# A decoder layer on one core: the weighted sum of the first batch one quad nearer to its scores, and a memory layout that follows the stages

## The chip, the cores and the metric

The kernel runs on one core of a Trainium2 chip. The metric is the device time of one execution in microseconds, the median of several timed runs. All data are float32. The engines are TensorE (PE; its weight loads are shown as PEld), VectorE (DVE), ScalarE (ACT), GpSimd (POOL) and SyncE (SP), which here only issues the transfers.

## The reference

The input x has 4 batches of 1024 tokens with 256 channels, and every batch has 77 context rows of 192 channels. Three sub-layers follow each other, each on the layer-normalised x and each with a residual:

```
q, k, v = split_heads(x @ wq.T / wk.T / wv.T, 16)          # head width 16
diff_sq  = max(|q|^2 + |k|^2 - 2 q.k, 0)
denom    = max((1 - |q|^2) * (1 - |k|^2), 1e-6)
distance = arccosh(max(1 + 2 * diff_sq / denom, 1))
x = x + (softmax(-distance) @ v) @ wo.T                    # self-attention, 1024 x 1024 per head

scores = (x @ Wq) . (ctx @ Wk) / 8                         # 16 heads of width 64, 77 keys
x = x + (softmax(scores) @ (ctx @ Wv)) @ Wo + bo           # cross-attention

e = argmax(mean_over_tokens(x) @ Wr + br)                  # one of 8 experts for a batch
x = x + relu(x @ W1[e] + b1[e]) @ W2[e] + b2[e]
```

## The kernel before, in words

**Preamble, once.** The kernel folds Wq with the keys, and the values with Wo, for all four batches: M (256 channels by 16 heads times 77 keys) replaces Wq and the keys, N (1232 rows of 256) replaces the values and Wo. Both are made in 24 chunks, in the order M, N, N, eight times. TensorE multiplies (L1150 for M, L1140 for N), VectorE scales and copies M chunks to a stage in on-chip memory (L1070), ScalarE copies N chunks (L483), and SyncE stores each stage to memory (L331 for M, L326 for N). There are 12 stages, so chunk 12 and those behind it wait until the store of the chunk 12 places earlier has landed. When all copies are made TensorE goes on to the transposes of the first batch (L1178). Before the first batch's q and k are turned (L522, L744), ScalarE and VectorE wait for every store. A stage of M holds, for each of its 128 partitions, 4 batches by 308 columns. The tensor in memory, `m_dram`, is laid out by batch, channel and column. Each batch loads its M (L347) and its N (L348 to L351) early, and TensorE first reads M in the cross-attention (L1403).

**The self-attention stage, once per batch.** A quad is four heads, 512 queries and 128 keys. A batch has 64 quads. Eight quads in a row, over the 8 key tiles, share four heads and one half of the queries and add into one accumulator, bank 6 of the matmul memory; so there are 8 groups of 8 quads. This text numbers quads from 0, and calls the pieces of quad q:

- scores(q): 8 matmuls of TensorE (L1314) into four banks;
- square(q): ScalarE squares the first bank (L541), or the first two banks when q divided by 4 leaves 3;
- z(q): VectorE clamps the second bank (L900) and the banks three and four (L902) and squares the second one (L907). When q divided by 4 leaves 3 only L902 is left, a light quad; the others are heavy. GpSimd squares the pair (L423);
- root(q): one square root of ScalarE over all four banks (L549);
- sum(q): 4 matmuls of TensorE (L1331), the weighted sum of the values. The first quad of a group has four more matmuls ahead of them (L1327), which start the accumulator anew;
- copy-out: when the last sum of a group is there, VectorE transposes the accumulator out of bank 6 (L786), later takes a reciprocal (L790), scales (L795) and, every second group, transposes back (L804).

**Order.** Each engine runs its own list. TensorE: for step q, scores(q), then `weigh` for the quads that `sums_behind(q, b)` names, which is quad q - 4 in the first batch (`LAG = 4`), then what stands beside. Batches 1 to 3 take sums in pairs, and also run the expert layer of the batch before beside the quads. ScalarE: square(q), then root(q - 2) (`RLAG = 2`). VectorE: z(q), then the piece of copying out that belongs to q - LAG. GpSimd: its squares in turn, and four normalisations (L415) at quads 49 to 52. What is waited for: scores(q) waits for square(q - 1), L900 of q - 1 and L902 of q - 2; sum(q) waits for root(q); L1327 waits for the copy-out of the group before. The quads rotate through 5 buffers (`NBUF`).

## Time and profile before

| | us |
|---|---|
| median of 3 runs (1387.86 to 1389.5) | 1388.78 |
| the profiled execution | 1392.22 |
| its span | 1390.4 |
| TensorE busy | 1336.3 (96%) |
| VectorE busy | 1029.1 (74%) |
| ScalarE busy | 865.9 (62%) |
| GpSimd busy | 619.4 (45%) |

The preamble and the first batch's projections end about 95 us after the start, and the first batch's 64 quads lie between 95 and 268 us. A row of a timeline has the start, the duration, the engine, the line, the operation with its tiles, and in brackets how long the engine had been idle ahead of it and what ended that. Durations of neighbours on one engine overlap by about 0.1 us, so a cadence is read from start to start.

### The profile page before, as it was taken

The page shows a single profiled execution, that of the slowest core. Times are in us where ns is not written, and L with a number is a line of the kernel's source. Part 1 is how long each engine was busy: PE and PEld are TensorE (multiplying, and loading weights), DVE is VectorE, ACT ScalarE, POOL GpSimd, SP SyncE. Part 2 cuts the span into 40 slices and gives each one's busy share as a digit, 9 for nine tenths or more (in the row PEclk, how much of TensorE's full clock was granted, in tenths as well). Part 3 has the DMA queues.
Part 4 walks back from the last instruction along what each step waited for, and adds up shares of the span by engine and source line. Part 5 has one row for each costly group of instructions (what it writes and reads, how often), then busy time and mean ns, then how long its engine had stood idle before and what let it go on. Part 6 is the DMA issues. An engine that isn't in the chain of part 4 may idle for free.

```text
span 1390.4 us, 27743 instructions
## 1 busy us (share of the span) xinstructions
PE 1336.3 (96%) x11656; PEld 667.7 (48%) x11656; DVE 1029.1 (74%) x1572; ACT 865.9 (62%) x904; POOL 619.4 (45%) x334
## 2 busy tenths in 40 slices
PE   7889999899999999999999999999999999999989
PEld 5662112377742233377662233268772223258737
DVE  1368999778768878777867878877868888967621
ACT  4539998733458888832448888843338888853310
POOL 1108988500148777700128877810107876920010
PEclk9999999999999999999999999999999999999989
DMA  6740000000220000010040000010040000000020
GB/s 173 240 156 1 2 1 1 2 1 0 67 73 2 2 2 17 2 46 1 0 139 1 2 2 16 2 47 0 1 138 2 2 2 17 2 17 1 1 65 31
DMA packets 38569, 44.48 MB, mean 32 GB/s; under 512 B 5633, under 2 KB 35545, under 8 KB 38425
## 3 DMA queue, kind: packets, MB, share of 16 engines
q1 hardware_dynamic: 38425, 42.48, 9.5%
q8 instruction: 101, 1.65, 0.5%
q14 instruction: 43, 0.35, 0.1%
HBM read 28.18 MB, written 14.29 MB: 31 GB/s over the span
## 4 chain that ended last, share of the span: by engine, by line
PE 80%; POOL 6%; DVE 5%; ACT 4%; issue 4%; DMA 1%; ACTq 0%; SPq 0%; POOLq 0%; DVEq 0%
PE PS L1314 14%; PE PS L1331 11%; PE PS L1440 10%; PE PS L1403 9%; PE PS L1253 8%; PE PS L1280 8%; POOL arena_t L423 4%; PE PS L1191 4%; PE PS L1426 2%; PE PS L1235 2%; ACT arena_t L541 2%; PE PS L1327 2%; PE PS L1220 2%; PE PS L1200 2%; POOL arena_w L415 2%
## 5 line engine op out<-in xcount | busy, mean ns | idle before, releaser
L423 POOL TENSOR_TENSOR arena_t<-arena_t 128x1024 f32<-128x1024 f32 x256 | 556.4, 2179 | 293.7 <-DVE arena_t L902 291.6
L549 ACT ACTIVATE arena_t<-arena_t 128x2048 f32<-128x2048 f32 x256 | 487.9, 1909 | 1.2 <-POOL arena_t L423 0.7
L902 DVE TENSOR_SCALAR arena_t<-PS 128x1024 f32<-128x1024 f32 x256 | 311.3, 1216 | 17.2 <-PE PS L1314 17.1
L1314 PE MATMUL PS<-kq 18*64 18x512 f32 (+1 forms) x4032 | 286.1, 614 | 21.4 <-ACT arena_t L541 17.0
L541 ACT ACTIVATE arena_t<-PS 128x512 f32<-128x512 f32 (+1 forms) x256 | 181.0, 707 | 125.0 <-PE PS L1314 121.4
L1331 PE MATMUL PS<-arena_t,v_aug 128*32 128x512 f32 x2048 | 252.9, 598 | 2.8 <-ACT arena_t L549 2.8
L900 DVE TENSOR_SCALAR arena_t<-PS 128x512 f32<-128x512 f32 x192 | 131.8, 687 | 86.0 <-PE PS L1314 84.6
L1314 PEld LDWEIGHTS PS<-kq 18*64 18x64 f32 (+1 forms) x4032 | 61.2, 131 | 208.1 <-issue 112.3
L399 POOL MEMSET arena_a<- 128x3328 f32 (+1 forms) x8 | 14.7, 1833 | 308.5 <-PE PS L1440 253.5
L1440 PE MATMUL PS<-arena_m,arena_a 128*128 128x256 f32 (+1 forms) x640 | 144.8, 380 | 0.4
L1403 PE MATMUL PS<-arena_m,x_xT 128*128 128x308 f32 x512 | 141.5, 424 | 2.5 <-DVE arena_t L968 2.5
L608 ACT ACTIVATE arena_a<-PS 128x512 f32<-128x512 f32 (+1 forms) x96 | 46.1, 524 | 153.9 <-PE PS L1426 153.8
L1331 PEld LDWEIGHTS PS<-arena_t,v_aug 128*32 128x32 f32 x2048 | 54.1, 109 | 177.0 <-issue 117.6
L907 DVE TENSOR_TENSOR arena_t<-arena_t 128x512 f32<-128x512 f32 x192 | 137.0, 713 | 0.0
L1440 PEld LDWEIGHTS PS<-arena_m,arena_a 128*128 128x128 f32 (+1 forms) x640 | 119.0, 190 | 17.3 <-ACT arena_a L608 1.9
L1253 PE MATMUL PS<-x_xT,arena_w 128*32 128x512 f32 (+1 forms) x760 | 123.6, 603 | 3.9 <-DMA arena_w<-in_L_ffn_W_dram 3.9
L1280 PE MATMUL PS<-arena_w,arena_a 128*32 128x256 f32 (+1 forms) x1664 | 121.6, 381 | 0.0
L1403 PEld LDWEIGHTS PS<-arena_m,x_xT 128*128 128x128 f32 x512 | 95.1, 190 | 36.5 <-DVE arena_t L968 4.3
L1280 PEld LDWEIGHTS PS<-arena_w,arena_a 128*32 128x32 f32 (+1 forms) x1664 | 69.7, 116 | 68.9 <-issue 39.9
L614 ACT ACTIVATE arena_t<-arena_t 128x1232 f32<-128x1232 f32 x32 | 39.4, 1231 | 61.9 <-DVE arena_t L968 61.8
L1253 PEld LDWEIGHTS PS<-x_xT,arena_w 128*32 128x32 f32 (+1 forms) x760 | 34.6, 120 | 86.3 <-issue 77.6
L975 DVE TENSOR_REDUCE psumr<-arena_t 128x16 f32<-128x1232 f32 x32 | 45.7, 1428 | 31.4 <-ACT arena_t L614 31.4
(118 smaller groups left out, 1246.5 us busy)
## 6 DMA issues: line engine op xcount, KB each, us to landing
arena_m<-m_cols_dram SPq DMA_DIRECT2D x4, 1232.0 KB
arena_m<-n_rows_dram SPq DMA_DIRECT2D x4, 1152.0 KB
arena_w<-in_L_ffn_W_dram SPq DMA_DIRECT2D x4, 1024.0 KB, 8.8
arena_w<-in_L_ffn_W_dram SPq DMA_DIRECT2D x4, 896.0 KB, 4.7
m_cols_dram<-kq SPq DMA_DIRECT2D x4, 616.0 KB, 7.7
n_rows_dram<-kq SPq DMA_DIRECT2D x8, 308.0 KB
m_cols_dram<-arena_t SPq DMA_DIRECT2D x4, 616.0 KB, 8.0
n_rows_dram<-arena_t SPq DMA_DIRECT2D x8, 308.0 KB
```

What stands on the lines that cost most here:

```text
L423: pool.tensor_tensor(zt, zt, zt, ALU.mult).then_inc(sem["z_sq_pair"], 1)
L541: act.activation(root[:, q % NBUF, 0:n * QW], PS[:, 0:n, :].rearrange("p j q -> p (j q)"), ACT.Square, bias=1.0).then_inc(sem["squared"], 1)
L549: act.activation(root[:, q % NBUF, :], root[:, q % NBUF, :], ACT.Sqrt, bias=-1.0).then_inc(sem["rooted"], 1)
L900: dve.tensor_scalar(z_second, PS[:, 1, :], 0.0, 1.0, ALU.max, ALU.add).then_inc(sem["z_second"], 1)
L902: dve.tensor_scalar(root[:, q % NBUF, 2 * QW:4 * QW], PS[:, pair_bank(q):pair_bank(q) + 2, :].rearrange("p j q -> p (j q)"), 0.0, 1.0, ALU ...
L907: dve.tensor_tensor(z_second, z_second, z_second, ALU.mult).then_inc(sem["z_sq_second"], 1)
L1253: mm = pe.matmul(bank[j * n:(j + 1) * n, :], W1_sb[:, c, ft * P + j * n:ft * P + (j + 1) * n], xT[:, c, half * 512:(half + 1) * 512], star ...
L1280: last = pe.matmul(place[j * n:(j + 1) * n, :], hT[:, f, t * P + j * n:t * P + (j + 1) * n], W2_sb[:, f, :], start=(f == 0), stop=(f == FT ...
L1314: mm = pe.matmul(PS[keys:keys + n, bank, :], kT[j * S:j * S + NF, g, kt * P + keys:kt * P + keys + n], qT[j * S:j * S + NF, g, qh * QW:(qh ...
L1331: mm = pe.matmul(acc[j * S:(j + 1) * S, :], v_aug[:, kt, 4 * g + j, :], root[:, q % NBUF, j * QW:(j + 1) * QW], start=False, stop=(kt == T ...
L1403: last = pe.matmul(PS[:, i, 0:4 * NK], xT[:, c, t * P:(t + 1) * P], Mb[:, c, 4 * i * NK:4 * (i + 1) * NK], start=(c == 0), stop=(c == CT - 1))
L1440: last = pe.matmul(x_place(t), pT[0:n, t % 2, k, :], Nb[0:n, k, :], start=(k == 0), stop=(k == PT - 1))
```

## The change

In the first batch the sum stands three quads behind the scores instead of four, and the copy-out on VectorE moves with it. The other batches keep their order. `m_dram` is now laid out as the stages are, by chunk, partition, batch and column: a stage is stored as 128 runs of 4928 bytes instead of 512 runs of 1232 bytes, and a batch's M is loaded as 1024 runs of 1232 bytes instead of 256 runs of 4928 bytes.

```diff
--- before.py
+++ after.py
@@ -157,7 +157,7 @@
         b1_sb = sb("b1_sb", [P, FT])
         b2_sb = sb("b2_sb", [P, C])
         n_dram = nc.dram_tensor("n_rows_dram", (B, NKEY, C), F32, kind="Internal").ap()
-        m_dram = nc.dram_tensor("m_cols_dram", (B, C, NKEY), F32, kind="Internal").ap()
+        m_dram = nc.dram_tensor("m_cols_dram", (CT * 4, P, B, 4 * NK), F32, kind="Internal").ap()
 
         PS = ctx.enter_context(nc.psum_tensor("PS", [P, 8, 512], F32))
 
@@ -200,9 +200,15 @@
         def hidden_place(f):
             return PS[:, 6 if f == 1 else 7, :]
 
+
+        def lag(b):
+            return LAG if b else LAG - 1
+
         def sums_behind(q, b):
-            if q >= QUADS or b == 0:
-                return (q - LAG,) if q >= LAG else ()
+            if b == 0:
+                return (q - lag(b),) if lag(b) <= q < QUADS + lag(b) else ()
+            if q >= QUADS:
+                return (q - LAG,)
             return (q - LAG, q - LAG + 1) if q >= LAG and q % 2 == 0 else ()
 
         def y_slots(q):
@@ -328,8 +334,8 @@
                 else:
                     done_m += 4
                     sp.wait_ge(once["m_out"], done_m)
-                    sp.dma_start(m_dram[:, i * P:(i + 1) * P, 4 * part * NK:4 * (part + 1) * NK].rearrange("b p k -> p b k"),
-                                 m_stage[st].rearrange("p b h k -> p b (h k)")).then_inc(stage_stored[st], 16)
+                    sp.dma_start(m_dram[4 * i + part], m_stage[st].rearrange("p b h k -> p b (h k)")
+                                 ).then_inc(stage_stored[st], 16)
             for st in range(STAGES):
                 sp.wait_ge(stage_stored[st], 16 * stored_in(st, len(CHUNKS)))
 
@@ -344,7 +350,8 @@
                 after(sp, "norm", TH, b)
                 if b:
                     after(sp, "xo", T, b - 1)
-                sp.dma_start(Mb, m_dram[b].rearrange("(c p) k -> p c k", p=P)).then_inc(sem["mn_in"], 16)
+                sp.dma_start(Mb.rearrange("p c (t k) -> p (c t) k", t=4), m_dram[:, :, b, :].rearrange("t p k -> p t k")
+                             ).then_inc(sem["mn_in"], 16)
                 sp.dma_start(Nb[:, 0:PT - 1, :], n_dram[b, 0:(PT - 1) * P, :]
                              .rearrange("(i p) o -> p i o", p=P)).then_inc(sem["mn_in"], 16)
                 sp.dma_start(Nb[0:LAST - 1, PT - 1, :], n_dram[b, (PT - 1) * P:NKEY, :]).then_inc(sem["mn_in"], 16)
@@ -906,7 +913,7 @@
                             after(dve, "z_second", by_vector(q + 1), b)
                             dve.tensor_tensor(z_second, z_second, z_second, ALU.mult).then_inc(sem["z_sq_second"], 1)
 
-                        i, at = (q - LAG + 1) // T - 1, (q - LAG + 1) % T
+                        i, at = (q - lag(b) + 1) // T - 1, (q - lag(b) + 1) % T
                         if 0 <= i < LAST_SUMS:
                             if at == 0:
                                 acc_out(i)
```

TensorE at the second group of the first batch, before: two rows of sum(7), two of scores(12), the start of the accumulator, sum(8), and scores(13). `s_acc_out` is the copy-out, `s_rooted` the root, `s_squared`, `s_z_second` and `s_z_pair` are square, L900 and L902.

```order
L1331 MATMUL PS<-arena_t,v_aug 32x512 [waits s_rooted]
L1331 MATMUL PS<-arena_t,v_aug 32x512 x3
L1314 MATMUL PS<-kq 64x512 [waits s_z_pair,s_squared]
L1314 MATMUL PS<-kq 64x512 x7
L1327 MATMUL PS<-kq,Gm 32x512 [waits s_acc_out]
L1327 MATMUL PS<-kq,Gm 32x512 x3
L1331 MATMUL PS<-arena_t,v_aug 32x512 [waits s_rooted]
L1331 MATMUL PS<-arena_t,v_aug 32x512 x3
L1314 MATMUL PS<-kq 64x512 [waits s_z_pair,s_z_second,s_squared]
L1314 MATMUL PS<-kq 64x512 x7
```

The same place after the change, where lines are 7 higher: sum(7), scores(11), the start of the accumulator, sum(8), and scores(12).

```order
L1338 MATMUL PS<-arena_t,v_aug 32x512 [waits s_rooted]
L1338 MATMUL PS<-arena_t,v_aug 32x512 x3
L1321 MATMUL PS<-kq 64x512 [waits s_z_pair,s_z_second,s_squared]
L1321 MATMUL PS<-kq 64x512 x7
L1334 MATMUL PS<-kq,Gm 32x512 [waits s_acc_out]
L1334 MATMUL PS<-kq,Gm 32x512 x3
L1338 MATMUL PS<-arena_t,v_aug 32x512 [waits s_rooted]
L1338 MATMUL PS<-arena_t,v_aug 32x512 x3
L1321 MATMUL PS<-kq 64x512 [waits s_z_pair,s_squared]
L1321 MATMUL PS<-kq 64x512 x7
```

The start of the accumulator and its wait have moved ahead of scores(12), to stand behind scores(11).

VectorE at the same place, before: the heavy quad 10, the light quad 11, the copy-out, and the heavy quad 12.

```order
L900 TENSOR_SCALAR arena_t<-PS 128x512 [waits s_pv,s_scored]
L902 TENSOR_SCALAR arena_t<-PS 128x1024
L907 TENSOR_TENSOR arena_t<-arena_t 128x512 [waits s_z_second]
L902 TENSOR_SCALAR arena_t<-PS 128x1024 [waits s_pv,s_scored]
L786 STREAM_TRANSPOSE rows_of<-PS 128x512 [waits s_pv]
L900 TENSOR_SCALAR arena_t<-PS 128x512 [waits s_pv,s_scored]
L902 TENSOR_SCALAR arena_t<-PS 128x1024
L907 TENSOR_TENSOR arena_t<-arena_t 128x512 [waits s_z_second]
```

And after the change: quad 10, the copy-out, quad 11, the reciprocal, and the first rows of quad 12.

```order
L907 TENSOR_SCALAR arena_t<-PS 128x512 [waits s_pv,s_scored]
L909 TENSOR_SCALAR arena_t<-PS 128x1024
L914 TENSOR_TENSOR arena_t<-arena_t 128x512 [waits s_z_second]
L793 STREAM_TRANSPOSE rows_of<-PS 128x512 [waits s_pv]
L909 TENSOR_SCALAR arena_t<-PS 128x1024 [waits s_pv,s_scored]
L797 RECIPROCAL recip_den<-rows_of 128x16 [waits s_acc_out]
L907 TENSOR_SCALAR arena_t<-PS 128x512 [waits s_pv,s_scored]
L909 TENSOR_SCALAR arena_t<-PS 128x1024
```

The copy-out stood behind the one row of the light quad 11; it now stands behind the three rows of the heavy quad 10, ahead of quad 11.

## Rows read from the trace of the kernel before

**Rows 1.** Busy time per engine (us, instructions), clock, DMA share, GB/s; two stretches, first batch.

```profile
120.00:140.00 20.00, 17.97 (x204) 3.44 (x200) 17.97 (x23) 19.91 (x18) 17.99 (x9) 1.00 0.01 2
230.00:240.00 10.00, 9.11 (x108) 2.09 (x100) 9.25 (x13) 9.01 (x9) 10.00 (x7) 1.00 0.01 2
```

**Rows 2.** TensorE in order of time: start us, us, line, operation; boundary of a group.

```profile
130.34 1.12 PE L1314 MATMUL PS<-kq 18*64 18x512 f32 x16 [0.60 <-ACT arena_t L541]
...
146.97 1.12 PE L1314 MATMUL PS<-kq 18*64 18x512 f32 x16 [0.17 <-ACT arena_t L541]
149.68 1.12 PE L1314 MATMUL PS<-kq 18*64 18x512 f32 x16 [0.60 <-ACT arena_t L541]
150.73 1.07 PE L1327 MATMUL PS<-kq,Gm 128*32 128x512 f32 x8
151.61 1.04 PE L1331 MATMUL PS<-arena_t,v_aug 128*32 128x512 f32 x8
152.58 0.69 PE L1314 MATMUL PS<-kq 18*64 18x512 f32 x8
```

**Rows 3.** ScalarE in order of time over the same boundary, same columns.

```profile
146.29 0.62 ACT L541 ACTIVATE arena_t<-PS 128x512 f32<-128x512 f32 x1
146.77 1.94 ACT L549 ACTIVATE arena_t<-arena_t 128x2048 f32<-128x2048 f32 x1
148.57 1.06 ACT L541 ACTIVATE arena_t<-PS 128x1024 f32<-128x1024 f32 x1
149.47 1.95 ACT L549 ACTIVATE arena_t<-arena_t 128x2048 f32<-128x2048 f32 x1
151.27 0.64 ACT L541 ACTIVATE arena_t<-PS 128x512 f32<-128x512 f32 x1
```

**Rows 4.** VectorE in order of time over the same boundary.

```profile
146.00 0.68 DVE L900 TENSOR_SCALAR arena_t<-PS 128x512 f32<-128x512 f32 x1
...
148.33 1.22 DVE L902 TENSOR_SCALAR arena_t<-PS 128x1024 f32<-128x1024 f32 x1
149.47 0.71 DVE L786 STREAM_TRANSPOSE rows_of<-PS 128x512 f32<-128x512 f32 x1
150.90 0.69 DVE L900 TENSOR_SCALAR arena_t<-PS 128x512 f32<-128x512 f32 x1 [0.73 <-PE PS L1314]
```

**Rows 5.** ScalarE and then TensorE at the end of the attention stage.

```profile
264.08 3.71 ACT L549 ACTIVATE arena_t<-arena_t 128x2048 f32<-128x2048 f32 x2
...
266.05 1.06 PE L1331 MATMUL PS<-arena_t,v_aug 128*32 128x512 f32 x8 [0.73 <-ACT arena_t L549]
```

**Rows 6.** Waits of 110 to 275 us: who for whom, us in total, times, longest.

```profile
PEld PS L1327 <- DVE rows_of L786: 6.1, 7, 0.9
```

**Rows 7.** Busy time, clock, DMA share, GB/s in stretches of the preamble.

```profile
35.00:56.00 21.00, 19.82 (x168) 18.02 (x166) 12.02 (x30) 12.38 (x24) 0.00 (x0) 1.00 0.79 258
36.80:38.50 1.70, 1.70 (x18) 1.62 (x16) 0.51 (x3) 1.48 (x4) 0.00 (x0) 1.00 0.98 337
62.00:65.00 3.00, 3.00 (x11) 2.27 (x10) 0.00 (x0) 1.79 (x3) 1.85 (x2) 0.50 0.74 231
87.00:89.00 2.00, 2.00 (x21) 2.00 (x19) 2.00 (x9) 1.78 (x5) 0.00 (x0) 1.00 0.77 298
```

**Rows 8.** Waits of 35 to 61 us, same columns as before.

```profile
ACT arena_t L483 <- DMA n_rows_dram<-arena_t: 4.8, 3, 2.6
DVE arena_t L1070 <- DMA m_cols_dram<-arena_t: 3.0, 1, 3.0
```

**Rows 9.** In order of time: TensorE restarts; SyncE loads M; TensorE first reads it.

```profile
60.15 3.65 PE L1178 MATMUL PS<-ident,arena_w 128*128 128x128 f32 x16 [5.34 <-issue]
...
85.64 0.38 SPq L347 DMA_DIRECT2D arena_m<-m_cols_dram  x1
...
268.84 3.38 PE L1403 MATMUL PS<-arena_m,x_xT 128*128 128x308 f32 x12
```

## The prediction

> **What bounds the kernel now.** I read the share of busy time per engine first, in the first batch only, because both edits act there: the new order holds for batch 0 alone, and the stores of M lie in the preamble. From 120 to 140 us ScalarE is busy 19.91 of 20 us, while TensorE has 17.97, VectorE 17.97 and GpSimd 17.99 [rows 1]. So ScalarE sets the pace of the quads, and three others stand within 10% of it. In such a pipeline a later sum costs nothing by itself; what counts is which wait becomes the last.
>
> ScalarE's own pace, start to start [rows 3]: from square(18) to square(19) 2.28 us (146.29 to 148.57), and from the long square(19) to square(20) 2.70 us. A group of eight quads has six of the first and two of the second kind, 13.68 + 5.40 = 19.08 us. Between scores(12) and scores(20) the clock shows 149.68 - 130.34 = 19.34 us [rows 2]. So 0.26 us per group are lost now, and they are lost at the start of the accumulator: TensorE needs 2.90 us from scores(20) to scores(21) (149.68 to 152.58) where ScalarE would allow 2.28.
>
> VectorE's copy-out (L786) is a wait today only for a weight load, 6.1 us in 7 times [rows 6]. The matmul L1327 starts 1.05 us behind the start of its scores, thus right when the scores leave the array's entrance, and the copy-out had ended 150.73 - 150.18 = 0.55 us earlier [rows 2, 4]. That half microsecond is all the slack it has.
>
> **Part 1: the sum three quads behind.** No instruction is added or dropped. TensorE, VectorE and ScalarE do the same work. What moves is the start of the accumulator (from behind scores(8i+4) to behind scores(8i+3)) and the copy-out that it waits for (from behind the light quad 8i+3 to behind the heavy quad 8i+2).
>
> Durations for the walk, all start to start. Scores to the first reader, 1.22 us (149.68 to VectorE's 150.90) [rows 2, 4]; I use it for ScalarE too. The three VectorE rows of a heavy quad, 148.33 - 146.00 = 2.33 [rows 4]. Copy-out 0.71 [rows 4]. L1327 to sum, 0.88; sum to the next scores, 0.97; scores to what follows, 1.05 [rows 2]. Square to its following root, 0.48 [rows 3]. Root start to the start of a sum that waits for it, 266.05 - 264.08 = 1.97 [rows 5]; with a root of some 1.9 us this leaves about 0.07 from an end to the release, which I also use from VectorE to TensorE.
>
> First, any two quads. Sum(q-3) now waits for root(q-3), which ScalarE runs right ahead of square(q), and the next scores queue behind it: root, sum, scores, square, root is 1.97 + 0.97 + 1.22 + 0.48 = 4.64 us for two quads, against ScalarE's own 4.56. So the lead that TensorE had over ScalarE is gone (square(19) waits for nothing today), and scores(8i+2) will end just as ScalarE wants them.
>
> Then the boundary. Take scores(18) at 0. VectorE starts the quad at 1.22, is through its three rows at 3.55 and ends the copy-out at 4.26. L1327 starts at 4.33, sum(16) at 5.21, scores(20) at 6.18, and square(20) at 7.40. Square(18) was at 1.22. That makes 6.18 us from square(18) to square(20), where ScalarE alone needs 4.98. Behind it the six squares up to square(26) take 14.10 by ScalarE, plus twice the 0.08 of the two-quad loop (behind the light quad's long square it vanishes): 14.26. Sum for a group 20.44, against 19.34: **+1.10 us**.
>
> There are seven boundaries. At one, around 230 to 240 us, GpSimd is the bound (10.00 of 10 us, with its four normalisations) [rows 1], so a late quad waits in a queue that is there anyway; I count 0.4 for it, between 0 and 1.10. The others count in full: 6 x 1.10 + 0.4 = **+7.0 us**. At the end of the stage nothing is won: the last three sums wait for three roots in a row [rows 5], with either lag.
>
> What queues behind the new wait: TensorE's own list, that is sum(8i) and scores(8i+4), and with these all three readers. VectorE's next L902 moves back by the copy-out's 0.7 us, and the root that needs that quad comes only two quads, some 5 us, later, so this queue has room.
>
> Bounds. Per boundary, at least 0.6: if VectorE began a heavy quad 0.3 earlier and releases were 0.05 each faster. At most 1.5: if TensorE needs a new weight load after the wait and every second quad pays the loop twice. Over the batch 3.6 to 10.5.
>
> **Part 2: M in memory as its stages stand.** In the preamble ScalarE waits 4.8 us and VectorE 3.0 us for the store of a stage that is to be filled again [rows 8], and TensorE stands idle 5.34 us ahead of L1178, until ScalarE's last copy [rows 9]. This is on the path. The last copy, chunk 23, waits for the store of chunk 11, and four of the twelve stores up to there are of M. A store of 1232-byte runs moved 337 GB/s at a share of 0.98, that is 344 at full share; the load of 4928-byte runs 298 at 0.77, that is 387 [rows 7]. For 630,784 bytes, 1.83 against 1.63 us: 0.20 each, four times, **-0.8 us**. Lowest: 0, if the queue is limited by the N stores between. Highest: if an M store falls from the 258 GB/s of the whole stretch [rows 7] to 387, 2.44 - 1.63 = 0.81 each, -3.3 us. The remaining stores are later and end before ScalarE and VectorE ask for them.
>
> The Trainium skill, page "DMA: Bandwidth & Descriptors", section Specifications, has transfers from 512 bytes up as long enough for the line rate. By it 1232 bytes are as good as 4928 and this term is 0, which makes the sum +7.0 instead of +6.2. The two rates of the trace, 344 and 387, speak a little against that, but one is a store and the other a load.
>
> The loads of M become four times as many runs. The first is issued at 85.64 us and first read at 268.84 [rows 9]; at the rates above it grows from 1,261,568 bytes / 387 = 3.3 to 3.7 us, under a cover of 180 us. The later ones are issued before the quads too. Cost: nothing.
>
> **Sum.** +7.0 - 0.8 = +6.2 us. On the profiled execution, 1392.22 + 6.2 = 1398.4; that execution stands 3.4 us above the median of the timed runs, so on the median 1388.78 + 6.2 = **1395.0 us**.
>
> **The rivals.**
>
> *A: the copy-out is not the last to come.* Then moving the start of the accumulator next to the long square is a gain: TensorE needs 1.05 + 0.88 + 0.97 = 2.90 us there and ScalarE leaves 2.70, so the 0.26 lost now shrinks to about 0.07 by group, 7 x 0.19 = 1.3. With part 2: 1388.78 - 1.3 - 0.8 = 1386.7 us, not slower. It decides if the copy-out ends within 1.05 us of the start of scores(8i+3), as it does where TensorE runs ahead of ScalarE. In the walk scores(19) starts at 2.36 (square(17) at -1.06, root(15) 0.48 later, sum(15) 1.97 later, 0.97 more) and the copy-out ends 1.9 behind that. For it: TensorE is idle 0.6 us ahead of scores(20) today. Against: VectorE's order is fixed, and 2.33 us of heavy quad cannot start before its scores are there.
>
> *B: both edits are hidden.* ScalarE goes on at 19.34 per group, and the N stores alone set the drain: 1388.8 us. Against it is what rows 3 leave: no slack on ScalarE.
>
> *C: the preamble gains much more.* The drain gets 3.3 us shorter, TensorE restarts at 56.9 instead of 60.15, and its clock does not fall. Today it had fallen when TensorE came back after 5.34 us idle: granted 0.50, the lower level of 1.2 GHz, over 62 to 65 us [rows 7]. About 5.2 us of work ran at half speed, worth 2.6. Together 7.0 - 3.3 - 2.6: 1389.9 us. Against: an idle time of 2 us must be enough to keep the clock, which no row shows.
>
> *D: every quad pays.* If each of the two releases of the two-quad loop (root to sum, scores to square) costs 0.08 more than I took, 30 pairs of quads pay 0.16 each: 1395.0 + 4.8 = 1399.8 us.
>
> **How the numbers follow.** Forecast 0.62, A 0.15, B 0.08, C 0.10, D 0.05. The forecast's own range is 1391 (six boundaries at 0.9, part 2 at -3.3) to 1398 (seven at 1.3, part 2 at 0). For eight in ten I take in C and B and half of A: 1387.5 to 1399.0. A measurement of this kernel can tell about 0.2%, 2.8 us: below 1386.0 is faster, above 1391.6 slower. Faster: half of A and a little of C, 0.09. Same: the rest of A, B, most of C and the low end of the forecast, 0.21. Slower: 0.70.
>
> **What would show it.** In the profile after, L1334 (L1327 before) must be preceded by an idle TensorE, released by the copy-out, once in eight quads; 20.4 us between the scores of neighbouring groups; ScalarE idle about 1.2 us at the square behind it and busy some 94% instead of 99%. In the preamble TensorE restarts at about 59.3 us, with the clock still down. The forecast is wrong if the groups stay at 19.3 us or below, if the copy-out ends ahead of the scores' end, or if the restart comes before 58 us.

## The result and the profile after

| | before | after |
|---|---|---|
| median, us | 1388.65 (1387.86 to 1389.5) | 1408.54 (1407.66 to 1410.61) |
| ratio | | 1.0142, interval 1.0129 to 1.0154 |
| profiled execution, us | 1392.22 | 1408.88 |

The changed kernel is 19.9 us slower. The forecast was 1395.0 us, the range ended at 1399.0: the sign was right, the size and the range were wrong. The profiled execution before stood 3.6 us above its median, so between the two profiles the difference is 16.7 us.

The page of the changed kernel: its span, the busy time of four engines, and the granted clock in 40 slices.

```profile
span 1407.1 us, 27743 instructions
PE 1345.1 (96%) x11656; PEld 668.2 (47%) x11656; DVE 1037.8 (74%) x1572; ACT 867.7 (62%) x904; POOL 620.0 (44%) x334
...
PEclk9989999799999999999999999999999999999989
```

Busy times grew little (TensorE's from 1336.3 to 1345.1 us); the rest of the added time is idle time, and the clock has a gap in the eighth slice (246 to 281 us), inside the first batch's quads. Two stretches of after, as in [rows 1]: busy time of PE, PEld, DVE, ACT, POOL, then clock, DMA share, GB/s.

```profile
120.00:140.00 20.00, 17.56 (x200) 3.38 (x200) 17.84 (x23) 18.98 (x17) 16.54 (x8) 1.00 0.01 2
160.00:200.00 40.00, 33.12 (x376) 6.54 (x376) 36.27 (x45) 36.38 (x31) 32.15 (x16) 1.00 0.01 1
```

ScalarE was busy 99.6% of 120 to 140 us; now it is 94.9% there and 90.9% (36.38 of 40) over 160 to 200. The stage in numbers, taken from the timelines of TensorE; all columns from "start to start" on are us between the first matmuls that start the accumulators of neighbouring groups (L1327 before, L1334 after), and the text calls the first of these numbers the first group, and so on:

| | scores(0) at | first start at | start to start, groups 0 to 7 | first read of M at |
|---|---|---|---|---|
| before | 95.50 | 112.0 | 19.35 19.34 19.43 19.34 19.43 22.91 21.88 | 268.84 |
| after | 89.23 | 107.3 | 20.56 21.19 21.59 21.19 21.60 25.03 26.68 | 285.68 |

Four things are to be seen in this table. The preamble ended 6.3 us earlier. Of that, a part is lost again before the first start of an accumulator (16.5 us before, 18.0 after, though the start now stands one quad, some 2.4 us, nearer). Only the first group is what was forecast, 20.56 for 20.44; the next four are 0.6 to 1.0 longer still. And the last two, and the way from the last start to the first read of M (15.1 before, 20.6 after), are far longer.

TensorE at the boundary of groups 1 and 2 after the change, in order of time as in [rows 2]: scores(18), scores(19), the start of the accumulator, sum(16), scores(20), later scores(25) and the next start.

```profile
144.35 1.12 PE L1321 MATMUL PS<-kq 18*64 18x512 f32 x16 [0.29 <-issue]
146.68 1.12 PE L1321 MATMUL PS<-kq 18*64 18x512 f32 x16
148.99 1.07 PE L1334 MATMUL PS<-kq,Gm 128*32 128x512 f32 x8 [1.19 <-DVE rows_of L793]
149.88 1.04 PE L1338 MATMUL PS<-arena_t,v_aug 128*32 128x512 f32 x8
150.85 1.11 PE L1321 MATMUL PS<-kq 18*64 18x512 f32 x16
...
163.62 1.12 PE L1321 MATMUL PS<-kq 18*64 18x512 f32 x16 [0.66 <-issue]
...
170.59 1.07 PE L1334 MATMUL PS<-kq,Gm 128*32 128x512 f32 x8 [1.19 <-DVE rows_of L793]
```

The start of the accumulator is preceded by an idle TensorE that the copy-out (L793 now) releases, as forecast. There is a second gap in the middle of the group, 0.66 us ahead of scores(25), which the forecast didn't have. ScalarE over the same time, its squares at quads 20 and 25:

```profile
152.07 0.60 ACT L548 ACTIVATE arena_t<-PS 128x512 f32<-128x512 f32 x1 [1.35 <-PE PS L1321]
...
164.83 0.60 ACT L548 ACTIVATE arena_t<-PS 128x512 f32<-128x512 f32 x1 [0.70 <-PE PS L1321]
```

And the waits of 110 to 285 us in which these two gaps appear (who for whom, us in total, times, longest):

```profile
ACT arena_t L548 <- PE PS L1321: 20.7, 16, 2.3
...
PE PS L1334 <- DVE rows_of L793: 6.8, 6, 1.2
```

ScalarE is idle 1.35 us at the boundary, which was forecast as 1.2, and 0.70 us more in the middle, which was not. VectorE is the engine behind both; its list around the boundary and around the second gap:

```profile
147.64 0.68 DVE L914 TENSOR_TENSOR arena_t<-arena_t 128x512 f32<-128x512 f32 x1
148.24 0.70 DVE L793 STREAM_TRANSPOSE rows_of<-PS 128x512 f32<-128x512 f32 x1
148.87 1.18 DVE L909 TENSOR_SCALAR arena_t<-PS 128x1024 f32<-128x1024 f32 x1
...
158.48 0.68 DVE L914 TENSOR_TENSOR arena_t<-arena_t 128x512 f32<-128x512 f32 x1
159.07 2.12 DVE L802 TENSOR_TENSOR pair_rows<-rows_of,recip_den 128x256 f32<-128x256 f32 x1
161.11 1.21 DVE L909 TENSOR_SCALAR arena_t<-PS 128x1024 f32<-128x1024 f32 x1
```

The copy-out at 148.24 is behind the rows of heavy quad 18, as forecast. The scaling (L802, L795 before) at 159.07 takes **2.12 us**. GpSimd at that moment, with the square that had just started:

```profile
158.64 2.27 POOL L430 TENSOR_TENSOR arena_t<-arena_t 128x1024 f32<-128x1024 f32 x1
```

Before the change the scaling was half as long. VectorE, GpSimd, and VectorE's last scaling of the batch, of the kernel before:

```profile
139.13 1.22 DVE L902 TENSOR_SCALAR arena_t<-PS 128x1024 f32<-128x1024 f32 x1
140.26 0.98 DVE L795 TENSOR_TENSOR pair_rows<-rows_of,recip_den 128x256 f32<-128x256 f32 x1
...
138.69 2.27 POOL L423 TENSOR_TENSOR arena_t<-arena_t 128x1024 f32<-128x1024 f32 x1
...
270.02 0.42 DVE L795 TENSOR_TENSOR pair_rows<-rows_of,recip_den 128x256 f32<-128x256 f32 x1
```

In both kernels the scaling ends 0.28 us behind the end of the GpSimd square that had started ahead of it: 138.69 + 2.27 = 140.96 and 141.24 before, 158.64 + 2.27 = 160.91 and 161.19 after. What differs is where it stands. Before, it came 1.57 us after the start of the GpSimd square, since a light quad (one row, L902) stood between; after, it comes behind a heavy quad and 0.43 us after that start. The last row of the kernel before is the last scaling of the batch, with no GpSimd square near it: 0.42 us. The seven scalings beside the quads are alike: 0.98 six times and 1.02 once before, 2.11 or 2.12 after.

### The profile page after: what moved, and what is told of

Its sections match the earlier page's. It is cut to its first block, busy times and chain, and to the rows that moved or that the text cites. A ratio compares the mean times of both kernels' runs of the same rounds, so it can differ in the third digit from the quotient of the medians.

```text
span 1407.1 us, 27743 instructions
## 1 busy us (share of the span) xinstructions
PE 1345.1 (96%) x11656; PEld 668.2 (47%) x11656; DVE 1037.8 (74%) x1572; ACT 867.7 (62%) x904; POOL 620.0 (44%) x334
## 3 DMA queue, kind: packets, MB, share of 16 engines
q8 instruction: 101, 1.65, 0.5%
## 4 chain that ended last, share of the span: by engine, by line
PE 80%; DVE 7%; POOL 4%; ACT 4%; issue 3%; DMA 1%; SPq 0%; ACTq 0%; DVEq 0%; POOLq 0%
PE PS L1321 14%; PE PS L1338 12%; PE PS L1410 10%; PE PS L1447 9%; PE PS L1260 8%; PE PS L1287 7%; PE PS L1198 4%; POOL arena_t L430 3%; ACT arena_t L556 3%; PE PS L1433 2%; PE PS L1242 2%; PE PS L1334 2%; PE PS L1227 2%; PE PS L1207 2%; DVE arena_t L914 1%
## 5 line engine op out<-in xcount | busy, mean ns | idle before, releaser
L909 DVE TENSOR_SCALAR arena_t<-PS 128x1024 f32<-128x1024 f32 x256 | 310.9, 1215 | 18.3 <-PE PS L1321 18.3
L1321 PE MATMUL PS<-kq 18*64 18x512 f32 (+1 forms) x4032 | 290.0, 622 | 14.4 <-issue 7.4
L1338 PE MATMUL PS<-arena_t,v_aug 128*32 128x512 f32 x2048 | 257.1, 607 | 14.4 <-ACT arena_t L556 14.2
L907 DVE TENSOR_SCALAR arena_t<-PS 128x512 f32<-128x512 f32 x192 | 131.7, 686 | 97.9 <-PE PS L1321 97.4
L914 DVE TENSOR_TENSOR arena_t<-arena_t 128x512 f32<-128x512 f32 x192 | 138.8, 723 | 0.0
```

Source lines behind the costliest of these rows:

```text
L907: dve.tensor_scalar(z_second, PS[:, 1, :], 0.0, 1.0, ALU.max, ALU.add).then_inc(sem["z_second"], 1)
L909: dve.tensor_scalar(root[:, q % NBUF, 2 * QW:4 * QW], PS[:, pair_bank(q):pair_bank(q) + 2, :].rearrange("p j q -> p (j q)"), 0.0, 1.0, ALU ...
L914: dve.tensor_tensor(z_second, z_second, z_second, ALU.mult).then_inc(sem["z_sq_second"], 1)
L1321: mm = pe.matmul(PS[keys:keys + n, bank, :], kT[j * S:j * S + NF, g, kt * P + keys:kt * P + keys + n], qT[j * S:j * S + NF, g, qh * QW:(qh ...
L1338: mm = pe.matmul(acc[j * S:(j + 1) * S, :], v_aug[:, kt, 4 * g + j, :], root[:, q % NBUF, j * QW:(j + 1) * QW], start=False, stop=(kt == T ...
```

## The experiments

All are built from the kernel after, except e8 and e11, which are built from the kernel before. "Lag" is the distance of sum and scores in batch 0.

| kernel | median, us | ratio to before, interval | start to start, groups 0 to 7 | scaling, us | half clock inside the quads |
|---|---|---|---|---|---|
| after | 1408.54 | 1.0142 (1.0129 to 1.0154) | 20.56 21.19 21.59 21.19 21.60 25.03 26.68 | 2.12 | 256.1 for 13.7 us |
| e1 lag only | 1405.97 | 1.0119 (1.0100 to 1.0138) | 20.55 21.19 21.59 21.19 21.59 25.03 26.04 | 2.12 | 255.6 for 6.8 |
| e2 layout only | 1389.00 | 1.0003 (0.9993 to 1.0014) | 20.95 19.34 19.44 19.34 19.43 22.91 21.87 | 0.98 | none |
| e3 share later | 1398.53 | 1.0071 (1.0055 to 1.0088) | 20.55 20.56 20.76 20.55 20.76 24.75 23.19 | 0.98 | none |
| e4 copy-out earlier | 1403.39 | 1.0103 (1.0086 to 1.0120) | 19.95 20.59 20.99 20.59 20.99 24.42 26.61 | 2.11 | 251.4 for 13.7 |
| e5 half square | 1397.72 | 1.0059 (1.0041 to 1.0078) | 20.55 20.55 20.74 20.55 20.74 24.75 23.47 | 1.26 | none |
| e6 both moves | 1393.05 | 1.0026 (1.0012 to 1.0040) | 19.95 19.95 20.16 19.95 20.16 24.15 22.66 | 0.98 | none |
| e7 two banks | 1392.26 | 1.0025 (1.0013 to 1.0037) | 19.61 19.61 19.61 19.61 20.77 24.75 23.20 | 0.98 | none |
| e8 share earlier, lag 4 | 1398.60 | 1.0078 (1.0051 to 1.0104) | 19.34 19.99 24.20 19.99 20.39 23.53 21.82 | 2.12 (the sixth 0.41) | 160.0 for 10.2 |
| e9 two banks, old layout | 1392.28 | 1.0036 (1.0024 to 1.0048) | 19.61 19.61 19.61 19.61 20.76 24.74 23.20 | 0.98 | none |
| e10 layout again | 1387.57 | 0.9993 (0.9981 to 1.0005) | 20.80, then as e2 | 0.98 | none |
| e11 early start, lag 4 | 1388.67 | 1.0004 (0.9995 to 1.0013) | 19.16 19.15 19.55 18.92 21.06 22.91 21.88 | 0.98 | none |

"Half clock inside the quads" gives the stretches of granted clock 0.50 that begin between the second and the last start of an accumulator. In all kernels, before included, TensorE also has one or two stretches of 3.4 to 10.2 us of half clock at the start of the stage, between 95 and 115 us, and six have a stretch behind the last start. In e2, e10 and e11 the second stretch, from 110.0, 111.2 and 110.7 us, falls into the first group. The first groups of e2 and e10 are 1.6 and 1.5 us longer than that of before, and this goes with it.

### e1 and e2: the two parts apart

e1 is the kernel after with the old layout:

```diff
-        m_dram = nc.dram_tensor("m_cols_dram", (CT * 4, P, B, 4 * NK), F32, kind="Internal").ap()
+        m_dram = nc.dram_tensor("m_cols_dram", (B, C, NKEY), F32, kind="Internal").ap()
-                    sp.dma_start(m_dram[4 * i + part], m_stage[st].rearrange("p b h k -> p b (h k)")
-                                 ).then_inc(stage_stored[st], 16)
+                    sp.dma_start(m_dram[:, i * P:(i + 1) * P, 4 * part * NK:4 * (part + 1) * NK].rearrange("b p k -> p b k"),
+                                 m_stage[st].rearrange("p b h k -> p b (h k)")).then_inc(stage_stored[st], 16)
```

(and its load of M as before). e2 is the kernel after with the old order:

```diff
         def lag(b):
-            return LAG if b else LAG - 1
+            return LAG
```

> The sum three quads behind, M in memory as before. The changed kernel's trace reaches scores(0) 6.3 us earlier than before (89.2 for 95.5 us) and then takes 23.1 us longer to the cross-attention. Theory: all of the loss is the lag's, all of that early gain the layout's, so this kernel stands 19 to 23 us above before, 1408 to 1412 us, and its groups of eight quads last 21.2 to 21.6 us. Rival: a part of the loss comes from where the shorter preamble puts the first batch against the clock's falls (half clock from 96 to 106 and from 256 to 270 us in the changed kernel); then this kernel loses only what my walk gave and the longer copy, 7 to 14 us: 1396 to 1403 us.

> M in memory as its stages stand, the sum four quads behind as before. Theory: the drain of the stores ends earlier, TensorE restarts at about 56.4 us instead of 60.15 with its clock up, scores(0) comes at 89.2 us, and the groups stay at 19.34 us: 6.3 us below before, 1382.4 us. Rival: the start of the first batch gives back 3.8 us as it did in the changed kernel (the fetch ahead of scores(1) and 10 us at half clock), 1386 us. My recorded term of -0.8 us would give 1387.9.

The lag alone gives 1405.97, the layout alone 1389.00 (1387.57 in e10, the same kernel). So the slowdown is the order's; the layout is worth nothing that can be measured. e1 stands a little below the 1408 to 1412 expected of it, and e2 far above the 1382.4 of its theory, which had taken after's early scores(0) for a gain of the layout. After stands 2.6 above e1. Their profiles have the same groups up to the sixth and differ in how long the clock was down, 13.7 and 6.8 us inside the quads. So do the executions: those of after had a mean granted clock of 0.986 to 0.988 and took 1407.7 to 1410.6 us, and e1's were 1406.65 and 1407.13 at 0.989, 1405.29 at 0.991 and 1402.23 at 0.993. Most of the 2.6 us goes with the clock, and the layout need have no part in it.

### e3: the scaling and the back one quad later

```diff
-                            elif at == 4:
+                            elif at == (4 if b else 5):
                                 share(i)
-                            elif at == 5 and i % 2:
+                            elif at == (5 if b else 6) and i % 2:
                                 back(i)
```

> The changed kernel with only the scaling (L802) and the transpose back (L811) one quad later in the first batch, where they stood before; the copy-out stays early. In the changed kernel L802 takes 2.12 us instead of 0.98 each of seven times. Theory: its new place puts its start ahead of a GpSimd square that it has to wait out, and this delays the quads behind it, so moving it back saves about 1 us a group, 6 to 7 us, 1402 us, more if the clock then stays up around 256 us (1398). Rival: VectorE has time for it and the copy-out's wait is all: 1408 us, with L802 at 0.98 again.

1398.53, 10.0 us less than after, with the copy-out and the sum left where the change put them. That is what was expected for the case in which the clock stays up as well (1398), and the mean granted clock was 0.993 in all four executions. TensorE at the boundary of e3, and then its scaling on VectorE:

```profile
143.15 1.11 PE L1321 MATMUL PS<-kq 18*64 18x512 f32 x16
145.53 1.11 PE L1321 MATMUL PS<-kq 18*64 18x512 f32 x16
147.52 1.06 PE L1334 MATMUL PS<-kq,Gm 128*32 128x512 f32 x8 [0.88 <-DVE rows_of L793]
149.37 1.11 PE L1321 MATMUL PS<-kq 18*64 18x512 f32 x16
...
158.73 0.98 DVE L802 TENSOR_TENSOR pair_rows<-rows_of,recip_den 128x256 f32<-128x256 f32 x1
```

With the scaling behind light quad 23 again, it takes 0.98 us as before, and what is left is the forecast's own mechanism: from scores(18) to scores(20) 149.37 - 143.15 = 6.22 us, for which the walk had 6.18, with the start of the accumulator released by the copy-out. The groups are 20.55 to 20.76, for 20.44.

### e4 and e6: the copy-out ahead of the last row of its quad

e4 is the kernel after with the copy-out between L909 and L914 (L917 there) of the heavy quad; e6 is that and e3's edit.

```diff
+                        i, at = (q - lag(b) + 1) // T - 1, (q - lag(b) + 1) % T
+                        if b == 0 and at == 0 and 0 <= i < LAST_SUMS:
+                            acc_out(i)
                         if not second_by_scalar(q):
                             after(dve, "z_second", by_vector(q + 1), b)
                             dve.tensor_tensor(z_second, z_second, z_second, ALU.mult).then_inc(sem["z_sq_second"], 1)
```

> The changed kernel with only the copy-out (L793) of the first batch one row earlier, between the two-bank clamp and the square of its quad. Theory: L1334 waits for the copy-out, 1.19 us a group, so 0.60 us earlier is 0.60 us less a group, 4 us in seven: 1404 us. Rival: something else behind L1334 limits the group (the longer L802): no change, 1408 us, and only the idle time moves.

> The changed kernel with the scaling one quad later and the copy-out one row earlier. Theory: the two costs add, since one delays quad 7 of a group and the other quad 4 of the next: 20.55 - 0.60 = 19.95 us a group, and 1398.5 - 4.2 = 1394.3 us, still above before. Rival: they share the same slack, and the second brings at most a half: 1396 to 1398 us.

Each of the first five groups is 0.60 shorter in e4 than in after, 21.19 to 20.59, and in e6 than in e3, 20.56 to 19.95. The times came near those expected (1403.39 for 1404, 1393.05 for 1394.3). A copy-out that starts 0.60 earlier (one row of VectorE) returns 0.60 per boundary, so it is the copy-out that comes last, and nothing else is close behind. VectorE in e4:

```profile
144.57 1.21 DVE L909 TENSOR_SCALAR arena_t<-PS 128x1024 f32<-128x1024 f32 x1
145.70 0.70 DVE L793 STREAM_TRANSPOSE rows_of<-PS 128x512 f32<-128x512 f32 x1
146.33 1.97 DVE L917 TENSOR_TENSOR arena_t<-arena_t 128x512 f32<-128x512 f32 x1
```

This came with a price that was not foreseen: the z·z row (L917), 0.68 us long elsewhere, takes 1.97 us when it stands behind the copy-out, since the GpSimd square has then started. It doesn't show in the length of the groups: the whole 0.60 came back in spite of it. Why is not shown; light quad 19 follows, which has one row for VectorE instead of three.

### e5: is it GpSimd's instruction that the scaling waits for?

At every quad with q % 8 == 6 in batch 0 GpSimd squares one bank of two, so its instruction is half as long; the other bank stays unsquared.

```diff
-                        zt = root[:, q % NBUF, 2 * QW:4 * QW]
+                        zt = root[:, q % NBUF, 2 * QW:(3 if b == 0 and q % 8 == 6 else 4) * QW]
```

> The changed kernel, but in the first batch GpSimd squares only one of its two banks for quad 6 of each group, so its square there lasts about 1.1 us instead of 2.27 (a part of the computation is left out). Theory: VectorE's scaling L802 stands still until the GpSimd square that runs beside it has ended, and then takes about 0.4 us; with 1.1 us less to wait, L802 takes about 1.0 us instead of 2.12, and the groups fall from 21.19 and 21.59 towards the 20.55 and 20.76 of the kernel with the scaling moved back: 4 to 6 us less than the changed kernel, 1403 us. Rival: L802 is slow for what it reads, not for GpSimd: it stays at 2.12 us, and the time at 1408 us.

VectorE and then GpSimd of e5:

```profile
156.29 0.68 DVE L914 TENSOR_TENSOR arena_t<-arena_t 128x512 f32<-128x512 f32 x1
156.89 1.26 DVE L802 TENSOR_TENSOR pair_rows<-rows_of,recip_den 128x256 f32<-128x256 f32 x1
...
154.12 3.75 POOL L430 TENSOR_TENSOR arena_t<-arena_t 128x1024 f32<-128x1024 f32 x2
```

Nothing on VectorE was changed, and its scaling went from 2.12 to 1.26 us. It ends at 158.15, and GpSimd's two instructions end at 154.12 + 3.75 = 157.87: 0.28 behind again. The time, 1397.72, is that of e3, and the clock didn't fall inside the quads either: 10.8 us came back where 4 to 6 were expected. Two edits that have only the shorter scaling in common give the same 10 to 11 us back.

### e7 and e9: no wait at the start of the accumulator

The accumulators of groups 0 to 4 alternate between banks 6 and 7, and a group waits for the copy-out of the group two before. e7 has this on top of e3; e9 is e7 with the old layout.

```diff
+        def acc_bank(b, i):
+            return 7 if b == 0 and i in (1, 3) else 6
...
                     if kt == 0:
-                        after(pe, "acc_out", i, b) if i else after(pe, "g_ready", G, b)
+                        if b == 0 and 1 < i < 5:
+                            after(pe, "acc_out", i - 1, b)
+                        elif b or i != 1:
+                            after(pe, "acc_out", i, b) if i else after(pe, "g_ready", G, b)
```

> The changed kernel with the scaling one quad later, and with the accumulators of groups 0 to 4 of the first batch alternating between two banks, so that the accumulator of groups 1 to 4 starts without waiting for the copy-out ahead of it. Theory: the copy-out's wait is what the lag of three costs beside the scaling; without it TensorE needs 2.90 us over the start of the accumulator where ScalarE leaves 2.70, and the groups that begin there last 19.3 to 19.5 us instead of 20.55, four times: 1398.5 - 4.4 = 1394 us. Rival: every quad pays at a lag of three, as the sum waits for its root: the groups stay at 20.2 us or above, 1397 us.

> The two-bank kernel (e7) with M in memory as before, so that the layout stands alone between the two. Theory: the layout is worth 0.8 us as its shorter stores let ScalarE copy the last chunks earlier, 1392.3 + 0.8 = 1393.1 us. Rival: the start of the preamble scatters more from one execution to the next (TensorE restarted at 56.8 us in a kernel with the old layout) and the layout is worth nothing: 1392.3 us. The groups of eight stay at 19.61 us in both.

TensorE of e7 at the same boundary: scores(19), the start, scores(20).

```profile
144.04 1.11 PE L1324 MATMUL PS<-kq 18*64 18x512 f32 x16
145.08 1.07 PE L1340 MATMUL PS<-kq,Gm 128*32 128x512 f32 x8
146.94 1.11 PE L1324 MATMUL PS<-kq 18*64 18x512 f32 x16
```

No idle time is left, and the groups are 19.61. That is still 0.27 above before, and above the 19.3 to 19.5 expected. TensorE's 2.90 us from scores(19) to scores(20) are above the 2.70 that ScalarE leaves at the long square; that the rest is the loop of root and sum over two quads is argued, not shown. So at lag 3 the start beside the long square is no gain even with the wait gone. The fifth to seventh groups wait as in e3, and are as long. e7 and e9 have nearly one median (1392.26 and 1392.28), but each was timed against its own executions of before, and the ratios, 1.0025 (1.0013 to 1.0037) and 1.0036 (1.0024 to 1.0048), leave room for 1.5 us in favour of the new layout as well as for nothing.

### e8: the scaling alone, at the old lag

The kernel before with the scaling and the back one quad earlier, that is, behind heavy quad 8i+6, where the change had put them.

```diff
-                            elif at == 4:
+                            elif at == (4 if b else 3):
                                 share(i)
-                            elif at == 5 and i % 2:
+                            elif at == (5 if b else 4) and i % 2:
                                 back(i)
```

> The kernel before (lag of four, old layout) with only the scaling (L795) and the transpose back one quad earlier in the first batch, thus in quad 6 of a group as in the changed kernel. Theory: L795 meets GpSimd's square at another time of its course and lasts about 2.1 us instead of 0.98, and as three engines have under 10% to spare the group takes 0.3 to 0.8 us more, 1391 to 1394 us. Rival: TensorE's lead of half a microsecond at a lag of four hides it: 1388.6 us.

1398.60, 10 us above before, where 2 to 5 were expected. VectorE's scaling, TensorE behind it and two groups later, and two windows (columns as above), of e8:

```profile
154.75 2.12 DVE L795 TENSOR_TENSOR pair_rows<-rows_of,recip_den 128x256 f32<-128x256 f32 x1
...
159.30 1.46 PE L1314 MATMUL PS<-kq 18*64 18x512 f32 x16 [1.46 <-DVE arena_t L900]
...
203.49 1.09 PE L1314 MATMUL PS<-kq 18*64 18x512 f32 x12 [1.46 <-DVE arena_t L900]
...
150.00:160.00 10.00, 7.94 (x96) 1.54 (x96) 9.91 (x11) 9.68 (x8) 7.68 (x4) 1.00 0.01 2
160.00:170.00 10.00, 10.00 (x64) 1.27 (x56) 6.90 (x9) 6.32 (x6) 7.03 (x4) 0.50 0.00 0
```

The scaling is 2.12 us, without any change of lag, copy-out or layout. It makes the groups 2, 4, 5 and 6 longer by 0.65, 0.65, 0.96 and 0.62; with 0.96 also for the third, an estimate from the fifth, that is about 3.8 us, and 0.8 more are ScalarE's wait for GpSimd ahead of the last root. The rest of the 9.4 us by which its stage is longer goes with the clock: TensorE waits 1.46 us for L900, which is queued behind the scaling, and from 160.0 us its granted clock is 0.50, the level of 1.2 GHz, for 10.2 us; that group is 24.20 where its like, the fifth, is 20.39, 3.8 us. A second stretch, 6.8 us from 269.2, covers the end of the stage. At 203.49 the same idle time of 1.46 us had no fall behind it.

The sixth scaling of e8 took 0.41 us. It started in the last 0.2 us of a normalisation of GpSimd (L415):

```profile
242.42 1.22 POOL L415 TENSOR_SCALAR arena_w<-x,meanvar,rstd 128x256 f32<-128x256 f32 x1
...
243.43 0.41 DVE L795 TENSOR_TENSOR pair_rows<-rows_of,recip_den 128x256 f32<-128x256 f32 x1
```

A z·z row of the kernel before, at 233.66, took its usual 0.68 us inside another of these normalisations, from 232.99 to 234.21. So it is the square that holds such a row up; this other instruction of GpSimd did not.

### e10: the layout once more

> The layout alone a second time, in more rounds, since the first measurement (1.0003, 0.9993 to 1.0014) holds both values. Theory: 0.8 us below before, a ratio of 0.9994. Rival: no difference, 1.0000, or the 0.4 us above that the first showed.

1387.57 over 12 executions, interval 0.9981 to 1.0005. Together with e2 (0.9993 to 1.0014) this bounds the layout to between 2.6 us faster and 1.9 us slower, with +0.4 and -1.0 us as the two differences themselves. Both intervals hold 0 and the -0.8 us of the forecast, so the runs don't decide between them.

### e11: a version that might beat both

Lag 4, two banks as in e7, and the start of an accumulator one quad ahead of its first sum, so beside the long square.

```diff
                         for i in sums_behind(q, b):
                             weigh(i)
+                            if b == 0 and i % T == T - 1 and i // T + 1 < 5:
+                                if i // T:
+                                    after(pe, "acc_out", i // T, b)
+                                start_sum(i // T + 1, b)
```

> The kernel before (lag of four, old layout) with the accumulators of groups 0 to 4 of the first batch in two banks by turns and the start of groups 1 to 4 moved one quad ahead, behind the last sum of the group before, where ScalarE's long square leaves 2.70 us. Theory: 2.90 us of TensorE against 2.70 costs less than 2.90 against 2.28, of which 0.26 us a group is lost now, so four groups fall from 19.34 towards 19.1 us, in all 1 us below before, 1387.5 us. Rival: VectorE, which then waits for nothing new but has only 3% to spare, keeps the group at 19.34: 1388.3 us.

Only the second to fourth numbers compare like with like, as both of their starts moved: 57.62 us together for 58.11 before, 0.16 a group, near the 0.19 that rival A had for a start beside the long square; in this profile that gain is there. The first number spans one quad less, and the half clock from 110.7 us; the fifth spans one more (21.06 for 19.43). The time, 1388.67, can't be told from before. No kernel of this study is measurably faster than before.

## Why the prediction was wrong

The step that failed is in part 1: "TensorE, VectorE and ScalarE do the same work", and, as what moves, only the start of the accumulator and the copy-out. With the lag, VectorE's whole list of pieces moves, since `at` is counted from `q - lag(b)`: the scaling and the back moved too. The scaling was never costed, and it does not keep its length when it is moved.

**What was missed, about 10 us.** The scaling moved from behind light quad 8i+7 to behind heavy quad 8i+6, into the start of a GpSimd square, and grew from 0.98 to 2.12 us. Against e3 the second to fifth groups are longer by 0.63, 0.83, 0.64 and 0.84, the sixth by 0.28, and the seventh by 3.49, of which some 0.75 should be the scaling's, an estimate from the others: 4.0 us. The last scaling costs 0.75 us more at the end of the stage, where GpSimd's last square waits for the row behind it and the last root waits for that square:

```profile
280.74 1.89 POOL L430 TENSOR_TENSOR arena_t<-arena_t 128x1024 f32<-128x1024 f32 x1 [1.50 <-DVE arena_t L909]
...
282.72 1.91 ACT L556 ACTIVATE arena_t<-arena_t 128x2048 f32<-128x2048 f32 x1 [0.75 <-POOL arena_t L430]
```

That makes 4.7 us. The remaining 2.7 of the seventh group, and 2.4 of the 3.1 behind the last start (20.6 against 17.5 in e7, which has neither the long scaling nor half clock there), go with the half clock, 5.1 us. Shown: that GpSimd's instruction is what the scaling waits for (e5), that moving it back removes the loss (e3), that moving it alone brings the loss (e8).

**The rule that would have told it.** In every profile here a scaling or a z·z row of VectorE, the instructions with two operands in on-chip memory, that starts behind a GpSimd square ends only when that square has ended. The Trainium skill, page "SBUF — State Buffer", section "Who interferes with whom", has it: a VectorE instruction with two SBUF inputs contends with a GpSimd instruction that reads SBUF, and whoever starts first keeps the shared pair for the whole instruction. The traces agree for the squares: 0.42 us alone, 0.98, 1.26 and 2.12 by how much of the GpSimd instruction was left. They don't for the normalisation, which reads on-chip memory too and started ahead of the sixth scaling of e8 (0.41 us) and of the z·z row of before at 233.66 (0.68 us). The trace of before already held the sign of it, 0.98 us beside 0.42 for one line and one shape.

**How the clock came in.** In the profile after, two instructions of VectorE in a row are held up by GpSimd, the z·z row, 1.85 us long, and the scaling, 2.11. TensorE waits 1.90 us for L907 behind them, and then its clock falls. VectorE, TensorE and two windows of after:

```profile
249.46 1.85 DVE L914 TENSOR_TENSOR arena_t<-arena_t 128x512 f32<-128x512 f32 x1
251.23 2.11 DVE L802 TENSOR_TENSOR pair_rows<-rows_of,recip_den 128x256 f32<-128x256 f32 x1
...
255.02 0.65 DVE L907 TENSOR_SCALAR arena_t<-PS 128x512 f32<-128x512 f32 x1
...
252.80 1.06 PE L1338 MATMUL PS<-arena_t,v_aug 128*32 128x512 f32 x8 [0.55 <-ACT arena_t L556]
255.77 1.77 PE L1321 MATMUL PS<-kq 18*64 18x512 f32 x16 [1.90 <-DVE arena_t L907]
...
247.00:256.00 9.00, 5.66 (x68) 1.49 (x68) 9.00 (x9) 7.94 (x7) 7.51 (x5) 1.00 0.00 0
256.00:269.00 13.00, 13.00 (x88) 1.99 (x81) 8.25 (x11) 7.62 (x6) 9.15 (x5) 0.50 0.00 1
```

TensorE was busy 5.66 of 9 us before it, with the clock at 1.00, and 13 of 13 behind it at 0.50. Of the thirteen profiles the four with a scaling of 2.1 us (after, e1, e4, e8) have such a fall inside the quads, and none of the other nine. The executions bear this out: their mean granted clock was 0.984 to 0.990 in after, e4 and e8, 0.989 to 0.993 in e1, and 0.993 or 0.994 in e3 and e5. Even so it is an association, not a rule that was tested by itself; e8 is the nearest to a test, since it differs from before only in the place of the scaling and back. An idle time of that size is not enough by itself either: the one of 1.46 us at 203.49 in e8 was not followed by a fall, nor was one of 1.65 us near the end of the stage in e7 and e9.

**The walk at the boundary held for its 6.18 us, less well for the group.** scores(18) to scores(20) 6.22 for 6.18 (e3), ScalarE's gap 1.35 for 1.2, one idle of TensorE per group in front of L1334 released by the copy-out, ScalarE busy 94.9% for "some 94%" at 120 to 140 us. But a group was 20.55 to 20.76 for 20.44 once the scaling was out of the way, and five such groups made 6.3 us for the 5.5 forecast. Even without the long scaling the kernel (e3, 1398.5) stood 3.5 us above the forecast and just outside the forecast's own range of 1391 to 1398.

**The boundary in GpSimd's stretch: mis-sized.** "a late quad waits in a queue that is there anyway; I count 0.4 for it." It measured 24.75 - 22.91 = 1.84 us in e3. In e6 the copy-out is 0.60 earlier and this group is 0.60 shorter too, 24.15: nothing was hidden. And the seventh group cost 1.31 for 1.10. Why a boundary there costs more than elsewhere stays open. One lead: in e3 two z·z rows of that stretch take 1.84 and 1.85 us behind GpSimd squares, at 241.89 and 245.39, where before had one of 1.58.

**The sum of part 1.** In the profiles, from the first start to the first read of M: 156.8 before, 178.4 after, and one quad of 2.4 us more of it belongs to that stretch at lag 3. That is +19.2 for +7.0. The missing 12.2 are the scaling 4.7, the clock 5.1, GpSimd's stretch 1.4 and the walk 1.0 (0.8 and 0.2). At the end of the stage the lag itself cost nothing, as forecast: e7 has 17.5 there for 15.1 + 2.4.

**Part 2: -0.8 forecast, nothing measured.** The bounds (0 to -3.3) hold it. e2 is 0.4 us above before and e10 1.0 below, with intervals that hold both 0 and -0.8. The price of one store was right in size. In the DMA records between 15 and 62 us the pieces of 1232 bytes moved at 21.3 to 22.0 GB/s on each DMA engine (five kernels with the old layout) and those of 4928 bytes at 24.1 to 25.1 (eight with the new), which for 16 engines and 630,784 bytes is some 0.2 us a store, as forecast. The Trainium skill, page "DMA: Bandwidth & Descriptors", section Specifications, has transfers from 512 bytes up as long enough for the line rate; the records differ from that by these 14%, and the measurement decides. What no run shows is the other half of the step, that the four shorter stores bring the end of the preamble forward. The waits of [rows 8] turned out to be of one execution: ScalarE's wait for the stores was 4.8 us there, 0.6 in e1 and none in e9 with the same old layout, and 2.7 in e2 and none in e10 with the same new one. TensorE's restart scatters too: 60.15 us in before, but 59.6, 58.0, 56.6 and 59.2 in e1, e9, e8 and e11 with the same layout.

**The preamble of after.** Rival C's picture came about in the profile after, not for C's reason. TensorE, then two windows, of after:

```profile
56.42 0.85 PE L1185 MATMUL PS<-ident,arena_w 128*128 128x128 f32 x6 [1.60 <-issue]
...
56.00:60.00 4.00, 3.58 (x21) 2.65 (x22) 0.00 (x0) 2.39 (x5) 3.47 (x2) 1.00 0.84 308
96.00:106.00 10.00, 10.00 (x56) 7.12 (x48) 5.13 (x7) 2.99 (x3) 3.49 (x2) 0.50 0.01 2
```

It restarts at 56.42 behind 1.60 us of idle time (5.34 before, [rows 9]) with the clock at 1.00, so scores(0) is 6.3 us earlier. That is what rival C would need, and by the forecast's own sign, a restart before 58 us, it was wrong here too. But the clock fell to 0.50 at 95.7 us, early in the stage, for 10.2 us, and most of the gain was gone at the first start of an accumulator: 4.8 us earlier, of which 2.4 are the nearer sum. e1 with the old layout has its first start at 106.7, earlier still. Where the stage begins with 10.2 us of half clock the gain is given back: from scores(0) to the first start after takes 18.0 us, and the other kernels at lag 3, with 3.4 us of half clock there, 14.3 to 14.8; e10's scores(0) was 4.4 us earlier than in before and its first start 0.4.

**The rivals.** A (the copy-out is not the last to come) is refuted by e4, B (all hidden) by every kernel at lag 3. D (every quad pays) named a per-quad price; nearly all of the extra came once per group, so D was wrong in mechanism, though its 1399.8 lay near e3's 1398.5. The gain that A priced at 0.19 per boundary shows only in e11, at lag 4, as 0.16. None of them, nor the range, had a second instruction that the move would hurt.

The account of the whole, by profiles: scores(0) -6.3, scores(0) to first start +1.5, first start to the read of M +21.6, the rest -0.1: +16.7. By medians it is 19.9, because the profile of before was slow by 3.6 and e1, e3 and after have their profiles within 0.7 of their medians.

## What to carry to other kernels

When an offset that places a list of pieces is changed, write down every piece that it places and the instruction that each will newly stand behind; the one named in the change may not be the one that costs. A duration may be carried to a new place only if what runs beside it is the same there: a spread in one line's durations (0.42 and 0.98 here) is a sign that it is not, and asks who else was running. And where TensorE's idle times grow in a stage that has kept it at full clock, ask what a clock fall would cost there, and put it in the range.

## What was not expected of the hardware

- A VectorE instruction with two operands in on-chip memory that starts behind a GpSimd square seems to do all its work when that square has ended: the 128x256 scaling ends 0.28 us later (in every kernel), the 128x512 z·z row 0.54 to 0.68 us later, as in e6, where GpSimd's square went from 145.88 to 147.77 and the row from 146.35 to 148.32. So its length is set by where it stands, 0.42 to 2.12 us and 0.68 to 1.97. The single-operand rows beside it (L909, 1.21 us) don't change.
- The other way round, GpSimd's square takes 2.27 us when a z·z row of VectorE started just ahead of it, and 1.89 when none did.
- The clock of TensorE fell inside the stage behind idle times of 1.90 us (after) and 1.46 us (e8), and about 5.1 us and 3.8 us went with it, more than the delays that made the gaps; an equal idle time of 1.46 us in e8 had no fall behind it.
